# The last attention stage of a four-layer graph network: ScalarE's exponential issued ahead of the slopes of the tile two ahead

## The edit

In ScalarE's loop over the 64 steps, the exponential of tile n and the slopes of tile n + 2 change places. Wait counts, buffers and the other engines' streams stay.

```
             slopes(0)
             slopes(1)
             for n in range(STEPS):
+                act.wait_ge(S["gat_logit_ready"], n + 1)
+                act.activation(gat_p[n % 4], gat_p[n % 4], ACT.Exp).then_inc(S["gat_exp_ready"], 1)
                 if n + 2 < STEPS:
                     slopes(n + 2)
-                act.wait_ge(S["gat_logit_ready"], n + 1)
-                act.activation(gat_p[n % 4], gat_p[n % 4], ACT.Exp).then_inc(S["gat_exp_ready"], 1)
                 if n == T:
                     copy_out(0)
                 if n == T + 1:
```

## What the kernel has to compute

```
h = x @ W.T
scores = a_src[None, :] + a_dst[:, None]
mask = (adj > 0)
s = where(scores > 0, scores, 0.2 * scores) * mask
s = s - max(s, axis=1)
e = exp(s) * mask
out = elu(e / (sum(e, axis=1) + 1e-8) @ h)
```

## Baseline

| | |
|---|---|
| median of 3 runs | 3103.7 us (3103.25 to 3104.72) |
| profiled execution | 3109.43 us |
| its span, first to last instruction | 3107.8 us |
| mean granted TensorE clock in it | 0.885 of full speed |
| busy: TensorE matmul, VectorE, ScalarE | 72%, 68%, 53% of the span |
| last attention stage, first slopes to end of the last matmul | 2221.4 to 2587 us |

### Profiler output for the unedited kernel

How to read it: one execution, slowest core, us unless ns; L and a number is a source line. 1 busy time by engine, 2 the same in 40 slices (tenths; PEclk the granted TensorE clock), 3 DMA queues, 4 the chain that set the end, 5 groups by cost and what they waited for, 6 DMA issues and landing times.

```text
span 3107.8 us, 21806 instructions
## 1 busy us (share of the span) xinstructions
PE 2231.5 (72%) x5969; PEld 943.9 (30%) x5969; DVE 2110.0 (68%) x2456; ACT 1636.6 (53%) x1518; POOL 222.2 (7%) x176
## 2 busy tenths in 40 slices
PE   4665245444489999999976699600288885999998
PEld 3111122211134444444432344300022222444443
DVE  7996999999959888889856555578688885100000
ACT  0002888888867777777746334367566764100000
POOL 1001422224300000000000000000000000000000
PEclk9997677777789999999997799855699997999999
DMA  7994657766533333323130388689755553888995
GB/s 255 347 346 188 230 221 266 270 257 237 212 145 100 103 104 126 108 95 109 41 135 0 109 283 272 202 343 381 268 193 193 178 190 104 275 289 276 301 297 170
DMA packets 216691, 638.57 MB, mean 205 GB/s; under 512 B 10650, under 2 KB 15050, under 8 KB 181418
## 3 DMA queue, kind: packets, MB, share of 16 engines
q1 hardware_dynamic: 210560, 606.87, 56.5%
q0 software_dynamic: 6064, 30.92, 2.6%
HBM read 631.26 MB, written 6.49 MB: 205 GB/s over the span
## 4 chain that ended last, share of the span: by engine, by line
PE 53%; DVE 18%; issue 16%; ACT 8%; DMA 3%; DVEq 1%; SPq 0%; POOL 0%; ACTq 0%; POOLq 0%
PE bank L611 21%; PE bank L493 13%; DVE arena L1343 7%; PE bank L684 7%; PE bank L736 4%; DVE arena L1623 2%; ACT arena L1025 2%; ACT arena L1062 2%; DMA arena<-in_adj 2%; DVE arena L1193 1%; PE bank L741 1%; PE bank L576 1%; DVE arena L1208 1%; PE bank L599 1%; PE bank L631 1%
## 5 line engine op out<-in xcount | busy, mean ns | idle before, releaser
L611 PE MATMUL bank<-arena 128*128 128x512 f32 x1536 | 661.3, 593 | 13.4 <-DVE arena L1428 13.4
L1343 DVE CUSTOM_DVE_ANT_0 arena<-arena 128x2048 f32<-128x2048 bf16 x192 | 461.6, 2451 | 25.4 <-ACT arena L838 12.8
L493 PE MATMUL bank<-arena 128*128 128x512 f32 x1024 | 448.9, 598 | 34.4 <-ACT arena L1088 32.8
L576 PE MATMUL bank<-arena 128*128 128x512 f32 x512 | 251.4, 650 | 307.5 <-ACT arena L845 252.1
L1428 DVE TENSOR_TENSOR arena<-arena 128x2048 f32<-128x2048 f32 x192 | 433.1, 2283 | 4.0 <-ACT arena L880 2.1
L838 ACT ACTIVATE arena<-arena,nmx 128x2048 f32<-128x2048 f32 x192 | 384.2, 2001 | 90.1 <-DVE nmx L1343 80.5
L611 PEld LDWEIGHTS bank<-arena 128*128 128x128 f32 x1536 | 292.5, 190 | 381.9 <-issue 381.7
L880 ACT ACTIVATE arena<-arena 128x2048 f32<-128x2048 f32 x128 | 244.4, 1910 | 142.6 <-DVE arena L1417 142.6
L1656 DVE TENSOR_TENSOR arena<-arena,bank 128x512 f32 x8 | 5.5, 687 | 438.7 <-PE bank L507 438.7
L736 PE MATMUL bank<-arena 128*128 128x512 f32 x512 | 240.3, 613 | 72.0 <-DVE arena L1623 72.0
L493 PEld LDWEIGHTS bank<-arena 128*128 128x128 f32 x1024 | 194.4, 191 | 277.4 <-issue 276.6
(11 more groups left out here) (234 smaller groups left out, 2402.3 us busy)
## 6 DMA issues: line engine op xcount, KB each, us to landing
arena<-in_adjT SPq DMA_DIRECT2D x384, 1024.0 KB, 5.5
arena<-in_adj SPq DMA_DIRECT2D x192, 1024.0 KB, 5.5
arena<-e_d POOLq DMA_DIRECT2D x6, 1024.0 KB, 10.9
arena<-nm_d POOLq DMA_DIRECT2D x6, 1024.0 KB, 6.8
arena<-gat_d POOLq DMA_DIRECT2D x6, 1024.0 KB, 8.6
arena<-in_x SPq DMA_DIRECT2D x4, 512.0 KB, 6.8
hT_d<-arena POOLq DMA_DIRECT2D x1, 2048.0 KB, 6.6
sup_d<-arena POOLq DMA_DIRECT2D x8, 256.0 KB, 6.2
```

The source lines that it names most:

```text
L493: last = pe.matmul(banks[0][:], stationary[:, B * g + b, :], groups[g][:, b, :], start=(g == 0 and b == 0), stop=(g == G - 1 and b == B - 1))
L576: last = pe.matmul(banks[2][:], H[:, t, :], groups[4 + g % 4][:, b, :], start=(t == 0), stop=(t == T - 1))
L611: last = pe.matmul(banks[B * half + b][:], hW[:, t, h * C:(h + 1) * C], probs[k % 4][:, b * CH:(b + 1) * CH], start=(t == 0 and h == 0), s ...
L1343: v.tensor_tensor_reduce(logits[k % 3], mask, e_row, FAR_UNIT, FAR, ALU.add, ALU.min, nmx[:, k:k + 1]).then_inc(S["logits_ready"], 1)
```

## Timing with the edit

Change in run time: -1.7%.

The changed kernel takes 3052.9 us (median of four, 3051.1 to 3054.4) beside 3104.2 (3103.3 to 3109.6): 0.9831 of the time before, 95% interval 0.9814 to 0.9848. In a later set, five runs beside nine, it is 3049.2 beside 3107.2, a ratio of 0.9818 (0.9804 to 0.9831). So the medians fell by 51.3 and by 58.0 us. The time forecast was 3050, the range 3043 to 3061. The profiled execution took 3054.37 us.

The account below looks back on a forecast made before the run. A loop of waits through ScalarE, 11.0 us for two tiles, was taken to bound the last attention stage. Gains of 1.9 + 1.8 + 25.2 + 3.6 + 21.4 = 53.9 us gave 3050 us, range 3043 to 3061.

Parts of the forecast that it names:

- VectorE sets the pace: Even stretch: VectorE's operations each see a 0.1 us handoff, a tile takes 4.86 us, 15 us less gain, 3065 us; chance 0.07.
- Step 1: Start of the stage: two slopes instead of three run ahead of table load and first exponential, all moves up 1.9 us.
- step 2: Tile 0 to 1 stays at 6.66 us, at worst 2.5 more; tile 1 to 2 falls from 6.39 to 4.60, 1.8 us.
- 3, tiles 2 to 31: Even stretch of the first half: 158.56 us becomes 29 x 4.60 = 133.40, a gain of 25.2 us.
- Step 4: Between the halves, tiles 31 to 35: 25.63 us becomes 22.0, gain 3.6 us; two stalls of some 2 us stay.
- 5, tiles 35 to 63: Second half: 152.15 us becomes 130.8, 28 tiles at 4.60 plus five transposes, a gain of 21.4 us.
- Buffers: Last attention stage: buffer release, not order, is what slopes wait for; 11.0 us reappear elsewhere, no change, 3104 us; chance 0.03.
- TensorE quicker: TensorE's 4.60 us holds removable idle time, VectorE's 4.46 is the pace: 10 us more gain, 3040 us; chance 0.03.
- the transfers: SP queue's tile loads can't keep up, weights wait for tiles; at 162 GB/s 6.5 us a tile, 3168 us; chance 0.02.

Follow-up runs that it names:

- few-denominators run: Changed kernel with the four products with the ones (denominator matmuls) left out in all tiles but the last of each half: 3036.1 us, 0.977 of before.
- few denominators: Kernel before, its order kept, with the denominator matmuls left out in all tiles but the last of each half: 3078.1 us, one execution.

## Afterwards

### Why the prediction was right, point by point

The place and the mechanism. ScalarE's in-order stream held exp(n) behind slopes(n + 2), whose wait was for TensorE's tile n - 2. The kernel before and three experiments fit this loop as the sum of its parts says: two tiles in a round (11.0 us, before), one (11.0 without the lower clock's share), three (TensorE's own 4.60 shows instead), and a round without the matmuls with the ones (10.0).

What binds after. TensorE's 4.60 us, by the windows and by the few-denominators run; VectorE is 0.13 behind. The rival "VectorE sets the pace" was the nearest: VectorE is busy 133 of 135 us. With that pace set by VectorE, in the few-denominators run, a tile takes 4.47 us, so no handoff adds itself to its durations. (The rival's 4.86 should read 4.84: 2.35, 2.29 and two handoffs of 0.1.)

The sum, by the starts of TensorE's tiles:

| step | forecast | measured |
|---|---|---|
| 1, start | 1.9 | 1.95 (tile 0 at 2230.92) |
| 2, tiles 0 to 1 / 1 to 2 | 0 / 1.8 | -0.84 / 1.79 |
| 3, tiles 2 to 31 | 25.2 | 25.16 (29 x 4.60 to the hundredth) |
| 4, turn of the halves | 3.6 | 3.91 |
| 5, tiles 35 to 63 | 21.4 | 21.39 |
| sum | 53.9 | 53.36 (last tile at 2528.90) |

Step 1 needed the table load to go ahead of its exponential's wait, and it does: the load starts at 2225.26, before the first of the two scores has ended, and so moves up by the 1.95 us of one slopes. TensorE's first tile then lasts longer:

```profile
2223.47 4.61 DVE L1613 SCALAR_TENSOR_TENSOR arena<-arena,s 128x2048 f32<-128x2048 f32 x2 [12.87 <-ACT arena L1025]
2225.26 1.28 ACT L1060 ACT_TABLE_LOAD   x1
2226.55 1.91 ACT L1060 ACTIVATE arena<-arena 128x2048 f32<-128x2048 f32 x1
...
2230.92 6.61 PE L736 MATMUL bank<-arena 128*128 128x512 f32 x8 [19.84 <-DVE arena L1623]
...
2238.42 3.70 PE L736 MATMUL bank<-arena 128*128 128x512 f32 x8
```

The step that was furthest off is step 2: I kept 6.66 us from tile 0 to tile 1 and it was 7.50, within the bound of 2.5 us more. TensorE started 1.95 us earlier, but in both profiles the granted clock is 0.50 up to 2236.5 us and 1.00 from 2237.5, so tile 0 spent longer at the lower level and some of the gain was given back. Step 4 came out 0.3 us better than forecast: tile 34 starts 17.1 us after tile 31, not 17.4. At the turn the clock stayed at 1.00, where it had been 0.93, and a tile there took 3.70 instead of 5.40; the forecast had taken the turn's 25.63 us of before with that slow tile in it.

The spans of the two profiled executions differ by 55.1 us, 1.7 more than the stage gave. All of it lies in one place of the spectral stage, where the same 64 records of TensorE, behind the same gap, take 29.43 us before and 27.73 after:

```profile
2864.31 29.43 PE L493 MATMUL bank<-arena 128*128 128x512 f32 x64 [1.60 <-ACT arena L1101]
```

```profile
2810.96 27.73 PE L493 MATMUL bank<-arena 128*128 128x512 f32 x64 [1.61 <-ACT arena L1101]
```

From 2865 to 2868 us the granted clock of the kernel before is 0.52; after, it is 1.00 in the same place. This belongs to that one execution and not to the change: the runs with five buffers and with few denominators, both in the order of before, take 27.73 us there. So 1.7 us of the 55.1 are luck. The agreement of the times is no finer than the runs either: the forecast of 53.9 us lies between the two differences of medians, 51.3 and 58.0, while the runs of one kernel spread over up to 7 us. The mechanism rests on the stage's rows, where sum and measurement are 0.5 us apart.

The rivals. "Buffers" is half right: a fifth buffer cures the gap (3053.7 us), but the changed order shows that it isn't needed (3052.9). The Trainium skill, Perfetto Trace Analysis, section Optimization Strategy, says that a gap that keeps coming back can mean too few buffers; the run with five buffers agrees. "TensorE quicker" falls: with TensorE busy 135 of 135 us, a tile still takes 4.60 us, of which the products with h are 3.63. The Trainium skill, TensorE: Matmul & The Clock Gate, section Back-to-back issue gap, gives a sustained pace of 131 ns for a 512-column matmul, from which the prediction estimated a tile of 2.8 us; the trace doesn't agree. These products are fp32 and stand as two records each.

The slower rival, the transfers, falls too: no wait of VectorE in the stage is for a tile's load, at 226 GB/s.

### What to carry to other kernels

When no engine of a stage is full, follow the chain once around and write down which tile each piece belongs to: the round's time divided by the tiles in flight is the pace, and an operation that belongs to another tile than its neighbours in the chain may be there only by program order. On an engine that works in order, put the instruction that needs nothing new ahead of the one that waits; here it cost nothing and was worth as much as a fifth buffer. Before promising a gain, work out every other loop and each engine's own time, and count only down to the largest: here a tile could only go from 5.47 to 4.60 us, and the next limit was 0.13 us below.

### What the runs showed of the hardware

TensorE's granted clock fell in some stretches with recurring gaps and not in others. In the kernel before, a gap of 1.7 us in every round of 11 us went with 1.00 over 169 us. With three buffers and the changed order, gaps of 2.11 us in rounds of 11.4 us went with 0.91 in the first half of the stage, and in two rounds of three a tile took 5.40 us instead of 3.70. In the second half of the same run the rounds are as long, but the idle time comes in two gaps, and the clock is 1.00 from 2486 to 2605 us:

```profile
2497.85 3.70 PE L736 MATMUL bank<-arena 128*128 128x512 f32 x8 [1.72 <-DVE arena L1623]
...
2502.85 3.70 PE L736 MATMUL bank<-arena 128*128 128x512 f32 x8 [0.33 <-DVE arena L1623]
```

With three buffers and the old order, gaps of 6.33 us went with 0.75, and every round was 2.65 us longer. So a stall there can cost more than its own length. What decides it isn't shown: behind the same gap of 1.60 us the clock fell in the profile before and not in the one after.
